# Stacks of queries and keys that land in the key tiles themselves, and TensorE's turning placed between the two lanes' scores

## The chip, the cores and the metric

One Trainium2 chip, eight cores, the same program on each with two of the sixteen sequences. The metric is device microseconds of the slowest core, the median of several executions. Engines: TensorE (PE, with its weight loads as PEld), VectorE (DVE), ScalarE (ACT), GpSimd (POOL), and SyncE (SP), which only issues transfers here.

## The reference, cut to what matters

Four residual stages run one after another: attention A, a mixture of experts, attention B, the mixture again. The change lies in attention B (x is 512 tokens by 128 features for each sequence):

```python
H, hd = 16, 8
q = (x @ Wq.T + bq).reshape(B, T, H, hd)         # k and v alike
scores = jnp.einsum('bqhd,bkhd->bhqk', q, k) * hd ** -0.5
scores = scores * jnp.exp(-alpha * abs(lag))     # a decay over the distance, no mask
attn = jax.nn.softmax(scores, axis=-1)
out = jnp.einsum('bhqk,bkhd->bqhd', attn, v).reshape(B, T, D) @ Wo.T + bo
```

## The kernel before, in words

A core works on two sequences, called lanes, with tensors of their own. Every engine's program is written out as a list of slots; lane 1 runs `OFFSET` = 4 slots behind lane 0, and in a slot an engine first serves lane 0, then lane 1. Semaphores tie the engines together.

Attention B has 64 units in a lane: 16 heads by 4 tiles of 128 queries. Four heads make a quad, and the two tiles of a half of the queries with the four heads of a quad are a group of 8 units; `unit_b` turns a unit's number into quad, head and tile. A unit passes these steps:

- score (TensorE, L1315): one product of 64 rows, 128 queries by 512 keys, into one of three PSUM banks that both lanes share (`single_banks`). Lane 0's and lane 1's scores of a slot always lie in opposite halves of TensorE's 128 rows.
- decay (VectorE, L969): times the decay, with the row maximum, PSUM to SBUF (`units`).
- shift (GpSimd, L454): maximum minus logit.
- turn (TensorE, L1330): eight transposes of 64 by 64, `LAG` = 3 slots after the score, into PSUM.
- exponential (ScalarE, L624): PSUM to SBUF (`probs_t`).
- once in 8 units of a lane, the values times the probabilities (TensorE, L1277, 32 products), which ScalarE keeps (L611); once in 16 units the turn of a quad's result (L1285) and its normalisation on VectorE (L948, L951).

A score unit is exact in float32 because query and key are split into a high and a low part: `qk_parts` holds high and low for the queries and for the keys, one feature to a row. For each quad `stack` (SP, L384) copies with eight transfers of 16 rows by 2 by 512 the four products' parts, high and low of either side, into a stack of 128 rows, queries into `q_stack` and keys into `k_stack`. In a half of 64 rows lie two heads. So the keys are then multiplied on GpSimd by a row mask that keeps one head of each half and zeroes the other (`pad_keys`, L435, two of 128 by 512 for each quad and lane), and the score's 64 rows read that padded tile, `k_pad`. `k_pad` holds attention A's keys before. SP issues the stacks in the order of `STACK_AT`; GpSimd's pads stand in its list after the slots that `PAD_AT` names.

On TensorE `both_b` writes a slot of both lanes as: the waits of both scores, both scores, the two turns, the rest (values, quad). A score waits for the bank that it takes: lane 0's for the decay of lane 1's unit two slots back, lane 1's for the decay of lane 0's unit one slot back.

```python
before = at - 2 + l
if 0 <= before - OFFSET * (1 - l) < UNITS:
    pe.wait_ge(decayed[1 - l], scored_before(1 - l, before + 1))
```

Of the kernel before, what the change touches and what calls it, by code (L numbers as in the profile page):

```python
# [19 lines left out]
P = 128  # L20
# [59 lines left out]
PAD_FIRST_AT = 10  # L80
PAD_AT = [10, 12]
GROUP_AT, KEEP_AT, TURN_AT, NORMALISE_AT = 1, 3, 4, 5
STACK_AT = [0, 5, 7, 23]
HALF_P = P // 2

HEAD_SLOTS = [8, PAD_FIRST_AT + 2]
# [15 lines left out]
def unit_b(n):  # L102

    quad, half, head, tile = n // (2 * GROUP), n // GROUP % 2, n // 2 % QUAD, n % 2
    return quad, head, 2 * half + tile


def hybrid_kernel(nc, x, wq_t, wk_t, wv, wo, bwq_t, bbq, bwk_t, bbk, bwv_t, bbv, bwo_t, bbo, alpha,
# [5 lines left out]
    with ctx:  # L114
# [22 lines left out]
        head_rows, pair_rows = sb("head_rows", [P, QUAD]), sb("pair_rows", [P, 2])  # L137
# [45 lines left out]
        q_stack, k_stack = [t[:, 0:QUADS, :] for t in parts], [t[:, QUADS:QUADS + 2, :] for t in parts]  # L183
        k_pad = sbs("k_pad", [P, K_SLOTS, SEQ], f32r)
# [58 lines left out]
        stacked, k_padded = [[sem(f"stacked{l}{g}") for g in range(QUADS)] for l in LANES], sems("k_padded")  # L243
# [100 lines left out]
        def _(sp):  # L344
# [10 lines left out]
            sp.dma_start(head_rows[:, :], c_head).then_inc(l_const, 16)  # L355
# [15 lines left out]
            def stack(l, g):  # L371

                if g == 0:

                    sp.wait_ge(halves_ready[l], 2)
                if g >= 2:

                    sp.wait_ge(k_padded[l], 2 * (g - 1))
                k_place = QUADS + g % 2
                for two in range(2):  # L380
                    feats = slice(ROW * g + 2 * HD * two, ROW * g + 2 * HD * two + 2 * HD)
                    for r in range(REPS):
                        first, q_half, k_half = HALF_P * two + 2 * HD * r, r // 2, 2 + r % 2
                        sp.dma_start(parts[l][first:first + 2 * HD, g:k_place + 1:k_place - g, :].bitcast(f32),  # L384
                                     qk_parts[l][feats, q_half:k_half + 1:k_half - q_half, :]).then_inc(stacked[l][g], 16)

# [14 lines left out]
        def _(pool):  # L401
# [23 lines left out]
            def pad_keys(l, g, which):  # L425

                if (g, which) == (0, 0):
                    pool.wait_ge(alpha_ready, 2)
                pool.wait_ge(stacked[l][g], 2 * REPS * 16)
                pad = 2 * g + which  # L430
                if pad >= K_SLOTS:

                    pool.wait_ge(sb_done[l], 2 * GROUP * (g - 2) + 2 * GROUP)
                hold(pool, pool_passed)
                nc.gpsimd.tensor_scalar(k_pad[l][:, pad % K_SLOTS, :], k_stack[l][:, g % 2, :].bitcast(f32), pair_rows[:, which:which + 1], 1.0,  # L435
                                        ALU.mult, ALU.mult).then_inc(k_padded[l], 1)
# [39 lines left out]
            def tail_a(l, k):  # L476
                if k == NORM_AT[A] + 1:
                    inverse_deviation(l, A, 1)

            def head_b(l, k):  # L480
                if k == 1:
                    inverse_deviation(l, B, 0)
                    pad_values(l)
                if k == 5:
                    second_input(l)
                if k >= PAD_FIRST_AT:
                    pad_keys(l, 0, k - PAD_FIRST_AT)

            def full_step_b(l, n):
                step_b(l, n)  # L490

                for which, at in enumerate(PAD_AT):
                    if n >= at and (n - at) % (2 * GROUP) == 0 and (n - at) // (2 * GROUP) + 1 < QUADS:
                        pad_keys(l, (n - at) // (2 * GROUP) + 1, which)
# [9 lines left out]
            run(head_a, step_a, tail_a, head_b, full_step_b, tail_b)  # L504
# [216 lines left out]
        def _(dve):  # L721
# [14 lines left out]
            def prepare_b():  # L736

                dve.wait_ge(l_const, 16 * 4)
                nc.vector.tensor_scalar(neg_alpha[:, :], neg_alpha[:, :], -1.0, None, ALU.mult).then_inc(alpha_ready, 1)
                nc.vector.tensor_tensor(pair_rows[:, :], head_rows[:, 0:2], head_rows[:, 2:4], ALU.add).then_inc(alpha_ready, 1)  # L740
# [308 lines left out]
        def _(pe):  # L1049
# [213 lines left out]
            def values_by_probs_b(l, r):  # L1263
# [11 lines left out]
                for j in range(TILES):  # L1275
                    for hh in range(QUAD):
                        mm = nc.tensor.matmul(shared_bank[ROW * hh:ROW * hh + ROW, HALF * half:HALF * half + HALF], v_b[l][:, j, QUAD * g + hh:QUAD * g + hh + 2, :].rearrange("p h c -> p (h c)"),  # L1277
                                              probs_tb[l][:, (QUAD * r + hh) % PT_SLOTS_B, j, :], start=(j == 0), stop=(j == TILES - 1))
# [9 lines left out]
            def scores_b(units):  # L1288

                for l, n in units:  # L1290
# [21 lines left out]
                for l, n in units:  # L1312
                    g, hh, i = unit_b(n)
                    rows = slice(HALF_P * (hh // 2), HALF_P * (hh // 2) + HALF_P)
                    nc.tensor.matmul(single_bank(l, n), q_stack[l][rows, g, P * i:P * i + P], k_pad[l][rows, (2 * g + hh % 2) % K_SLOTS, :],  # L1315
# [155 lines left out]
```

## Time and profile before

| | us |
|---|---|
| median of 3 runs | 413.79 (413.62 to 429.32) |
| the profiled execution's own time | 414.68 |
| its span on the slowest core (core 6) | 412.8 |
| the other cores' spans | 409.1 to 412.5 |

The span runs from the first to the last instruction of core 6; 1.9 us of the execution lie around it. Attention A ends near 186 us, the first mixture runs to about 230, attention B's scores from 244.7 to 366, and the second mixture to the end.

### The profile page before, as it was taken

What the parts mean: (1) busy time and instruction counts of PE and PEld (TensorE: products, weight loads), DVE (VectorE), ACT (ScalarE), POOL (GpSimd) and SP (SyncE); (2) the same over time, 40 slices, a digit from 0 to 9 for tenths busy, and PEclk for the clock granted to TensorE, in tenths of its full rate; (3) what the DMA queues carried; (4) which work ended last, traced back from release to release, by engine and by line L of the source; (5) the groups of instructions that cost most, each with busy time, mean ns of one, the idle gap of its engine ahead of it and who ended that gap; (6) DMA issues with size and microseconds to landing.
All of it is one profiled execution on the core that took longest, in us unless ns stands there. A gap on an engine that the chain in (4) does not pass through costs nothing. (4 is left out here: it accounts for less than half of the span.)

```text
span 412.8 us, 10761 instructions; the slowest of 8 cores (409.1 to 412.8 us)
## 1 busy us (share of the span) xinstructions
PE 343.0 (83%) x3700; PEld 257.1 (62%) x3700; DVE 248.1 (60%) x998; ACT 262.9 (64%) x700; POOL 184.1 (45%) x299
## 2 busy tenths in 40 slices
PE   1498898899889988999999826978878788787996
PEld 1365665666566656668989514656656666665885
DVE  2675655655565554531587836677777777735584
ACT  1358998999999999871166303566565665662364
POOL 1614444434444444440101518887897896740000
PEclk9996999999999999999999975599999999998699
DMA  7710000000000000000000066551000000000001
GB/s 176 208 41 2 2 1 2 2 2 2 1 2 2 4 2 2 0 3 2 2 0 2 0 97 102 97 91 30 2 2 2 2 4 2 2 2 2 1 2 51
DMA packets 11510, 9.80 MB, mean 24 GB/s; under 512 B 2848, under 2 KB 8896, under 8 KB 11456
## 3 DMA queue, kind: packets, MB, share of 16 engines
q1 hardware_dynamic: 10112, 8.25, 9.9%
q10 hardware_dynamic: 1344, 0.85, 0.8%
q8 instruction: 30, 0.49, 0.5%
q14 instruction: 24, 0.20, 0.1%
HBM read 4.38 MB, written 0.52 MB: 12 GB/s over the span
## 5 line engine op out<-in xcount | busy, mean ns | idle before, releaser
L445 POOL TENSOR_SCALAR units<-units,inverse_sum 128x128 f32<-128x128 f32 (+3 forms) x128 | 66.4, 532 | 98.2 <-DVE inverse_sum L881 98.0
L624 ACT ACTIVATE probs_t<-R 128x512 f32<-128x512 f32 x128 | 69.8, 596 | 58.9 <-PE R L1330 56.5
L454 POOL TENSOR_SCALAR units<-units,max_b 128x512 f32<-128x512 f32 x128 | 87.4, 695 | 25.8 <-DVE max_b L969 22.6
L892 DVE CUSTOM_DVE_ANT_0 units<-R,causal 128x128 f32<-128x128 f32 (+3 forms) x128 | 57.9, 485 | 61.9 <-issue 29.7
L584 ACT ACTIVATE units<-units,neg_max 128x128 f32<-128x128 f32 (+3 forms) x128 | 72.6, 574 | 5.4 <-DVE neg_max L892 5.3
L969 DVE CUSTOM_DVE_ANT_0 units<-R,decay 128x512 f32<-128x512 f32 x86 | 57.6, 688 | 24.1 <-issue 17.5
L1315 PE MATMUL R<-k_pad,parts 64*128 64x512 f32 x86 | 35.8, 536 | 20.5 <-DVE max_b L969 12.7
L571 ACT ACTIVATE probs_t<-R 128x128 f32<-128x128 f32 (+3 forms) x128 | 49.4, 444 | 5.0 <-PE R L1220 4.9
L1330 PEld LDWEIGHTS R<-ident,units 64*128 64x128 f32 x1024 | 47.4, 148 | 5.8 <-issue 2.0
L1201 PE MATMUL R<-k_pad,parts 64*128 64x384 f32 (+3 forms) x384 | 49.2, 351 | 0.6 <-ACT probs_t L571 0.5
L1330 PE MATMUL R<-ident,units 64*128 64x64 f32 x1024 | 47.9, 233 | 0.4 <-POOL units L454 0.2
L1220 PE MATMUL R<-ident,units 64*128 64x64 f32 x640 | 34.1, 228 | 12.6 <-DVE neg_max L892 10.0
L1220 PEld LDWEIGHTS R<-ident,units 64*128 64x128 f32 x640 | 28.8, 140 | 21.6 <-issue 14.9
L1173 PE MATMUL O<-probs_t,tokens 128*64 128x512 f32 (+3 forms) x256 | 38.0, 438 | 1.6 <-issue 1.6
L1201 PEld LDWEIGHTS R<-k_pad,parts 64*128 64x128 f32 x384 | 31.4, 190 | 11.5 <-issue 7.3
L969 DVE CUSTOM_DVE_ANT_0 units<-O,decay 128x512 f32<-128x512 f32 x42 | 28.9, 688 | 14.3 <-issue 14.3
L411 POOL TENSOR_TENSOR rstd<-var_eps,minus_half 128x4 f32<-128x4 f32 x8 | 8.2, 1026 | 62.4 <-DVE var_eps L774 62.4
L1277 PE MATMUL O<-probs_t,heads_a 128*32 128x256 f32 x512 | 31.3, 385 | 1.1 <-DVE tokens L951 0.8
L1315 PEld LDWEIGHTS R<-k_pad,parts 64*128 64x128 f32 x86 | 13.8, 201 | 28.9 <-issue 25.9
L1173 PEld LDWEIGHTS O<-probs_t,tokens 128*64 128x64 f32 x256 | 17.8, 136 | 19.7 <-issue 15.6
L1315 PE MATMUL O<-k_pad,parts 64*128 64x512 f32 x42 | 22.4, 534 | 7.6 <-DVE max_b L969 5.7
L584 ACT ACTIVATION_READ_ACCUMULATOR units<-units,neg_max 128x1 f32 x128 | 27.0, 211 | 0.0
(145 smaller groups left out, 594.1 us busy)
## 6 DMA issues: line engine op xcount, KB each, us to landing
parts<-heads_a SPq DMA_DIRECT2D x64, 64.0 KB, 2.4
heads_a<-in SPq DMA_DIRECT2D x2, 512.0 KB, 11.0
tokens<-in SPq DMA_DIRECT2D x2, 256.0 KB, 5.8
probs_t<-in ACTq DMA_DIRECT2D x2, 256.0 KB, 7.2
probs_t<-in SPq DMA_DIRECT2D x2, 256.0 KB, 9.4
wo_sb<-in SPq DMA_DIRECT2D x1, 512.0 KB, 13.4
out<-tokens SPq DMA_DIRECT2D x4, 128.0 KB, 1.9
decay<-in SPq DMA_DIRECT2D x1, 448.0 KB, 6.2
```

The source lines that it names most:

```text
L445: nc.gpsimd.tensor_scalar(probs_a[l][:, m % P_SLOTS[A], 0:cols], probs_a[l][:, m % P_SLOTS[A], 0:cols], inverse_sum[l][:, m:m + 1], 1.0, A ...
L454: nc.gpsimd.tensor_scalar(logits_b[l][:, m % P_SLOTS[B], :], logits_b[l][:, m % P_SLOTS[B], :], -1.0, max_b[l][:, m:m + 1], ALU.mult, ALU. ...
L571: nc.scalar.activation(probs_t[l][:, h % PT_SLOTS_A, 0:i + 1, P * i:P * i + P].rearrange("p j (a c) -> p a j c", a=2), turned_halves(l, A, ...
L584: nc.scalar.activation(probs_a[l][:, e % P_SLOTS[A], 0:cols], probs_a[l][:, e % P_SLOTS[A], 0:cols], ACT.Exp, scale=-1.0, bias=neg_max[l][ ...
L624: nc.scalar.activation(probs_tb[l][:, t // 2 % PT_SLOTS_B, :, P * (i % 2):P * (i % 2) + P].rearrange("p j (a c) -> p a j c", a=2), turned_ ...
L892: nc.vector.tensor_tensor_reduce(out=probs_a[l][:, n % P_SLOTS[A], 0:cols], in0=scores_bank(l, n)[:, 0:cols], in1=causal[:, SEQ - cols:SEQ ...
L969: nc.vector.tensor_tensor_reduce(out=logits_b[l][:, e % P_SLOTS[B], :], in0=single_bank(l, e), in1=decay[:, first:first + SEQ], scale=1.0, ...
L1173: mm = nc.tensor.matmul(O[l][DK * hh:DK * hh + DK, P * j:SEQ], v_a[l][:, j, DK * (h % V_HEADS):DK * (h % V_HEADS) + DK], probs_t[l][:, h % ...
L1201: mm = nc.tensor.matmul(scores_bank(l, n)[:, 0:cols], q[rows, slot, queries], k[rows, slot, 0:cols], start=(which == 0), stop=(which == 2))
L1220: mm = nc.tensor.transpose(to[:, half, HALF_P * j:HALF_P * j + HALF_P], of[rows, P * j:P * j + P], ident[rows, rows])
L1315: nc.tensor.matmul(single_bank(l, n), q_stack[l][rows, g, P * i:P * i + P], k_pad[l][rows, (2 * g + hh % 2) % K_SLOTS, :], start=True, sto ...
L1330: mm = nc.tensor.transpose(to[:, half, HALF_P * j:HALF_P * j + HALF_P], of[rows, P * j:P * j + P], ident[rows, rows])
```

## The change

The stacks are interleaved: the rows of the two pairs of a quad's heads no longer lie in blocks. Feature f (0 to 15) of a pair goes to row 8 f + 2 r + pair for the product r, so each transfer writes 16 rows that lie 8 apart. The keys of a pair land in a tile of `k_pad` of their own; its other rows stay zero. That zero is written once for each lane by a memset of 128 by 2048 on GpSimd at the end of attention A (`zero_keys`), and `pad_keys`, `k_stack`, the mask and its load are gone. `k_pad` now lies in `parts`, so that one transfer writes queries and keys. The heads of a quad are scored in the order 0, 2, 1, 3. The stacks of the third and fourth quad wait for the scores of the quad two before, and are issued later (slots 16 and 32 in place of 7 and 23). In `both_b` TensorE's order in a slot is now: lane 0's score, both turns, lane 1's score, the rest; each score is preceded by its own waits alone.

```diff
-PAD_FIRST_AT = 10
-PAD_AT = [10, 12]
+HEAD_ORDER = [0, 2, 1, 3]
-STACK_AT = [0, 5, 7, 23]
+STACK_AT = [0, 5, 16, 32]
-        parts = sbs("parts", [P, QUADS + 2, SEQ], f32r)
+        parts = sbs("parts", [P, QUADS + 2 + K_SLOTS, SEQ], f32r)
-        k_pad = sbs("k_pad", [P, K_SLOTS, SEQ], f32r)
+        q_stack, k_pad = [t[:, 0:QUADS, :] for t in parts], [t[:, QUADS + 2:, :] for t in parts]
...
                 if g == 0:
                     sp.wait_ge(halves_ready[l], 2)
+                    sp.wait_ge(keys_zeroed[l], 1)
                 if g >= 2:
-                    sp.wait_ge(k_padded[l], 2 * (g - 1))
+                    sp.wait_ge(sb_done[l], 2 * GROUP * (g - 1))
+                for r in range(REPS):
+                    for pair in range(2):
+                        first, k_place, q_half, k_half = 2 * r + pair, QUADS + 2 + 2 * (g % 2) + pair, r // 2, 2 + r % 2
+                        feats = slice(ROW * g + 2 * HD * pair, ROW * g + 2 * HD * pair + 2 * HD)
+                        sp.dma_start(parts[l][first:P:HD, g:k_place + 1:k_place - g, :].bitcast(f32),
                                      qk_parts[l][feats, q_half:k_half + 1:k_half - q_half, :]).then_inc(stacked[l][g], 16)
...
+            def zero_keys(l):
+                pool.wait_ge(sa_done[l], UNITS)
+                nc.gpsimd.memset(k_pad[l].bitcast(f32), 0.0).then_inc(keys_zeroed[l], 1)
             def tail_a(l, k):
+                if k == 1:
+                    zero_keys(l)
...
-                    if n % (2 * GROUP) in (0, 2):
-                        pe.wait_ge(k_padded[l], 2 * g + hh + 1)
...
             def both_b(n):
-                scores_b([(l, n[l]) for l in LANES if n[l] < UNITS])
+                scores_b([(0, n[0])] if n[0] < UNITS else [])
                 turn_lanes_b(dict(enumerate(n)), n[0])
+                scores_b([(1, n[1])] if n[1] < UNITS else [])
```

The first place is TensorE's list in the middle of attention B, four slots from one value product to the next. Before:

```order
L1277 MATMUL O<-probs_t,heads_a 32x256 x16
L1315 MATMUL O<-k_pad,parts 128x512
L1315 MATMUL R<-k_pad,parts 128x512
L1330 MATMUL R<-ident,units 128x64 x16
L1315 MATMUL R<-k_pad,parts 128x512
L1315 MATMUL O<-k_pad,parts 128x512
L1330 MATMUL R<-ident,units 128x64 x16
L1315 MATMUL R<-k_pad,parts 128x512 x2
L1330 MATMUL R<-ident,units 128x64 x16
```

The same engine and place in the changed kernel, where the score is L1289, the turn L1304 and the value product L1256:

```order
L1256 MATMUL O<-probs_t,heads_a 32x256 x16
L1289 MATMUL R<-parts 128x512
L1304 MATMUL R<-ident,units 128x64 x16
L1289 MATMUL O<-parts 128x512
L1289 MATMUL R<-parts 128x512
L1304 MATMUL R<-ident,units 128x64 x16
L1289 MATMUL R<-parts 128x512
L1289 MATMUL O<-parts 128x512
L1304 MATMUL R<-ident,units 128x64 x16
```

The second score of each slot moved behind the slot's sixteen transposes, where it meets the first score of the next slot; after a value product one score stands alone ahead of the transposes, and ahead of the next value product one stands alone behind them.

The second place is GpSimd's list at the end of attention A in the changed kernel: L432 is attention A's normalisation of a unit (L445 before), L423 the new memset.

```order
L432 TENSOR_SCALAR units<-units,inverse_sum 128x128
L432 TENSOR_SCALAR units<-units,inverse_sum 128x256
L432 TENSOR_SCALAR units<-units,inverse_sum 128x384
L423 MEMSET parts 128x2048
L432 TENSOR_SCALAR units<-units,inverse_sum 128x512
L423 MEMSET parts 128x2048
```

Before, the normalisation of 512 columns, lane 1's last unit, stood right behind that of 384; now lane 0's memset stands between them.

## Rows read from the trace of the kernel before

**Rows 1.** Stretches of attention B: busy time (instructions) of PE, PEld, DVE, ACT, POOL, then granted clock, transfers

```profile
244.00:266.00 22.00, 16.94 (x154) 12.56 (x158) 14.61 (x44) 8.00 (x15) 17.26 (x26) 0.50 0.62 101
266.00:357.00 91.00, 74.88 (x1306) 55.51 (x1300) 66.84 (x224) 56.37 (x110) 73.44 (x109) 1.00 0.10 18
```

**Rows 2.** Waits from 267 to 355 us: total, times, longest

```profile
PE R L1315 <- DVE max_b L969: 10.1, 20, 0.5
```

**Rows 3.** Timeline of TensorE: start, length, line, [idle before <- releaser]

```profile
302.90 1.93 PE L1277 MATMUL O<-probs_t,heads_a 128*32 128x256 f32 x32
304.76 0.50 PE L1315 MATMUL R<-k_pad,parts 64*128 64x512 f32 x2
...
307.78 0.47 PE L1315 MATMUL R<-k_pad,parts 64*128 64x512 f32 x1 [0.50 <-DVE max_b L969]
```

**Rows 4.** Timeline of VectorE in the same slots

```profile
305.43 0.69 DVE L969 CUSTOM_DVE_ANT_0 units<-R,decay 128x512 f32<-128x512 f32 x1 [1.50 <-issue]
...
306.93 0.69 DVE L969 CUSTOM_DVE_ANT_0 units<-O,decay 128x512 f32<-128x512 f32 x1 [0.19 <-issue]
...
307.55 0.69 DVE L969 CUSTOM_DVE_ANT_0 units<-R,decay 128x512 f32<-128x512 f32 x1
...
308.42 0.69 DVE L969 CUSTOM_DVE_ANT_0 units<-R,decay 128x512 f32<-128x512 f32 x1 [0.18 <-issue]
```

**Rows 5.** Timeline of GpSimd in the same slots

```profile
306.34 2.87 POOL L454 TENSOR_SCALAR units<-units,max_b 128x512 f32<-128x512 f32 x4 [0.53 <-DVE max_b L969]
```

**Rows 6.** Timeline of TensorE, a slot with a single score

```profile
361.19 0.50 PE L1315 MATMUL R<-k_pad,parts 64*128 64x512 f32 x1 [0.40 <-DVE max_b L969]
361.30 0.89 PE L1330 MATMUL R<-ident,units 64*128 64x64 f32 x16
362.11 1.93 PE L1277 MATMUL O<-probs_t,heads_a 128*32 128x256 f32 x32
```

**Rows 7.** Timeline of TensorE, first scores after four successive value products

```profile
275.12 0.50 PE L1315 MATMUL R<-k_pad,parts 64*128 64x512 f32 x1
...
282.42 0.51 PE L1315 MATMUL R<-k_pad,parts 64*128 64x512 f32 x2
...
289.82 0.50 PE L1315 MATMUL O<-k_pad,parts 64*128 64x512 f32 x1
...
297.48 0.49 PE L1315 MATMUL R<-k_pad,parts 64*128 64x512 f32 x1
```

**Rows 8.** Timeline, start of attention B: pads, first scores, later slots, first value product

```profile
243.75 1.36 POOL L435 TENSOR_SCALAR k_pad<-parts,pair_rows 128x512 fp32r<-128x512 f32 x2 [8.79 <-DMA parts<-heads_a]
...
244.70 0.76 PE L1315 MATMUL R<-k_pad,parts 64*128 64x512 f32 x1 [7.18 <-POOL k_pad L435]
...
249.78 0.76 PE L1315 MATMUL O<-k_pad,parts 64*128 64x512 f32 x1 [1.80 <-POOL k_pad L435]
...
251.57 0.79 PE L1315 MATMUL O<-k_pad,parts 64*128 64x512 f32 x1
...
256.93 0.79 PE L1315 MATMUL O<-k_pad,parts 64*128 64x512 f32 x1
257.49 1.09 PE L1330 MATMUL R<-ident,units 64*128 64x64 f32 x16
...
265.64 2.27 PE L1277 MATMUL O<-probs_t,heads_a 128*32 128x256 f32 x32
```

**Rows 9.** SP's stack transfers (length of an issue; first and last start); a load's issue

```profile
L384 SPq DMA_DIRECT2D parts<-heads_a x4: 592/592/596, 243.8 to 245.7; - x4
...
21.11 0.43 SPq L369 DMA_DIRECT2D bo_sb<-in  x1
```

**Rows 10.** Timeline, end of attention A on GpSimd and TensorE; then a memset of attention B

```profile
184.70 0.69 POOL L445 TENSOR_SCALAR units<-units,inverse_sum 128x512 f32<-128x512 f32 x1 [0.38 <-DVE inverse_sum L881]
...
184.87 1.04 PE L1220 MATMUL R<-ident,units 64*128 64x64 f32 x18
...
231.85 1.00 POOL L459 MEMSET heads_a<- 128x1088 f32 x1
```

More of the change, by code:

```diff
@@ L102, in unit_b @@
 def unit_b(n):
-    quad, half, head, tile = n // (2 * GROUP), n // GROUP % 2, n // 2 % QUAD, n % 2
+    quad, half, head, tile = n // (2 * GROUP), n // GROUP % 2, HEAD_ORDER[n // 2 % QUAD], n % 2
     return quad, head, 2 * half + tile
@@ L242, in hybrid_kernel @@
         qkb_psum, qkb_plain, qkb_hi, halves_ready = sems("qkb_psum"), sems("qkb_plain"), sems("qkb_hi"), sems("halves_ready")
-        stacked, k_padded = [[sem(f"stacked{l}{g}") for g in range(QUADS)] for l in LANES], sems("k_padded")
+        stacked, keys_zeroed = [[sem(f"stacked{l}{g}") for g in range(QUADS)] for l in LANES], sems("keys_zeroed")
         values_zeroed, values_padded = sems("values_zeroed"), sems("values_padded")
@@ L375, in stack @@
                     sp.wait_ge(halves_ready[l], 2)
+                    sp.wait_ge(keys_zeroed[l], 1)
                 if g >= 2:
-                    sp.wait_ge(k_padded[l], 2 * (g - 1))
[L379 to L384, printed above, removed]
+                    sp.wait_ge(sb_done[l], 2 * GROUP * (g - 1))
[4 more added lines that the diff above has]
+                        sp.dma_start(parts[l][first:P:HD, g:k_place + 1:k_place - g, :].bitcast(f32),
                                      qk_parts[l][feats, q_half:k_half + 1:k_half - q_half, :]).then_inc(stacked[l][g], 16)
@@ L423, in second_input @@
                                         ALU.add).then_inc(bo_added[l], 1)
[L425 to L436, printed above, removed]
+            def zero_keys(l):
+                pool.wait_ge(sa_done[l], UNITS)
+                nc.gpsimd.memset(k_pad[l].bitcast(f32), 0.0).then_inc(keys_zeroed[l], 1)
             def step_a(l, n):
@@ L485, in head_b @@
                     second_input(l)
[L486 to L494, printed above, removed]
             def tail_b(l, k):
@@ L502, in round_weights @@
                 nc.gpsimd.tensor_scalar(hi[:, :], raw, 1.0, 1.0, ALU.mult, ALU.mult).then_inc(weights_hi, 1)
-            run(head_a, step_a, tail_a, head_b, full_step_b, tail_b)
+            run(head_a, step_a, tail_a, head_b, step_b, tail_b)
         @block.scalar
@@ L1277, in values_by_probs_b @@
                         mm = nc.tensor.matmul(shared_bank[ROW * hh:ROW * hh + ROW, HALF * half:HALF * half + HALF], v_b[l][:, j, QUAD * g + hh:QUAD * g + hh + 2, :].rearrange("p h c -> p (h c)"),
-                                              probs_tb[l][:, (QUAD * r + hh) % PT_SLOTS_B, j, :], start=(j == 0), stop=(j == TILES - 1))
+                                              probs_tb[l][:, (QUAD * r + HEAD_ORDER.index(hh)) % PT_SLOTS_B, j, :], start=(j == 0), stop=(j == TILES - 1))
                 mm.then_inc(pvb_done[l], 1)
@@ L1311, in scores_b @@
                         pe.wait_ge(decayed[l], n - len(single_banks) + 1)
[L1312 to L1315, printed above, removed]
+                    rows = slice(HALF_P * (hh % 2), HALF_P * (hh % 2) + HALF_P)
+                    nc.tensor.matmul(single_bank(l, n), q_stack[l][rows, g, P * i:P * i + P], k_pad[l][rows, 2 * (g % 2) + hh // 2, :],
                                      start=True, stop=True).then_inc(sb_done[l], 1)
```

8 lines of the change are left out of this document (2 added, 6 removed).

## The prediction

> **What bounds the kernel now.** I went from the page's slices to the stretches, then to the waits of one stretch, then to the timelines of each engine over a few slots. Outside attention B the change touches two places only, so the stretches of attention B come first [rows 1]: from 244 to 266 us TensorE is granted half its clock, from 266 to 357 the full one. In the second stretch no engine is full: TensorE 75 of 91 us, GpSimd 73, VectorE 67. That is the picture of a loop of waits, and the list of waits says which: scores wait for the decay on VectorE, 0.5 us each time [rows 2].
>
> The timelines give the loop. A slot of two lanes takes 1.51 us: 304.76 to 307.78 is two of them [rows 3]. A pair of scores that starts at 307.78 lets its first decay start at 308.42, so score to decay is 0.64 us [rows 3, 4]. The decay that began at 306.93 lets the pair at 307.78 start, so decay to score is 0.85 us. 0.64 + 0.85 = 1.49: that is the slot. The cause is in the code: lane 1's score waits for lane 0's decay of the slot before, and lane 0's score, which needs only an older decay, stands behind the same waits. VectorE's two decays lie 0.62 apart (306.93, 307.55), so VectorE alone would need 1.24 a slot, and it sits idle 0.18 before each first decay [rows 4]. In one slot of four the value product follows; it holds TensorE for 1.86 us (302.90 to 304.76). Four slots then make a cycle: 7.30 us, or 7.40 and 7.66 where a quad's turn and normalisation of lane 0 or lane 1 fall into it [rows 7].
>
> **The change, part by part.**
>
> *TensorE's order in full-clock slots.* Lane 0's score no longer waits for the newest decay. I step one cycle from its first slot. A is lane 0's score, B lane 1's, a and b their decays, in us from the first score after a value product. B comes 0.92 after A, since one score and sixteen transposes took that (361.19 to 362.11) [rows 6]; A waits for the b two slots back plus 0.85, B for the a one slot back plus 0.85; a decay starts 0.64 after its score or 0.62 after the decay before it.
> Slot 1: A 0, a 0.64, B 0.92, b 1.56. Slot 2: A 0.92, a 2.18 (VectorE), B 1.84, b 2.80. Slot 3: A 2.41 (for the b at 1.56), a 3.42, B 3.33, b 4.04. Slot 4: A 3.65, a 4.66, B 4.57, b 5.28. Then the value product. B stands alone before it; a score alone costs between 0.11 (when the transposes behind it started) and 0.50 (its record) [rows 6]. I take 0.25, nearer the first, as the record includes a tail that later work overlaps. So the next cycle starts at 4.57 + 0.25 + 1.86 = 6.68, for 7.30: **0.62 less**.
> What could hold the turns, and now lane 1's score behind them? The shift starts 0.91 after its decay (305.43 to 306.34) and takes 0.72 (2.87 for four) [rows 4, 5]. Shifts queue in order; the b of slot 1 is shifted by 3.2, and slot 4 turns it at 3.76. The last of the cycle is shifted at about 7.5 and turned in the third slot of the next cycle after that. So GpSimd hides, with 0.5 us to spare.
> Twelve such cycles fill the second stretch's 91 us [rows 1]. Six carry a quad. Its turn (TensorE) and its normalisation (VectorE) fall on the two engines that make the new cycle, so its gain lies between 0 and 0.62; I take 0.25, below the middle, because in the old cycles the same work already cost 0.10 and 0.36 although both engines had room [rows 7]. Sum: 6 x 0.62 + 6 x 0.25 = 5.2, and 0.4 in the shorter cycle after them: **-5.6**.
>
> *The start of attention B.* The first stack lands at 243.75, where GpSimd's pad starts; the first score follows at 244.70 [rows 8]. Without the pad it starts at once, 0.9 earlier. Lane 1's stack is what matters: its eight transfers are issued right behind, 0.63 apart (243.8 to 245.7 is three intervals) [rows 9], so it lands at 243.75 + 8 x 0.63 = 248.8; before, the pad and a handover made that a score at 249.78 [rows 8], behind which lane 0's score and turns of that slot waited too. Now lane 0's are done by then, lane 1's score starts at 248.9 and with it the next slot, which began at 251.57. Stepping as above at the half clock (score to decay 0.93, since the record is 0.76 to 0.79 for 0.50), slot 8 starts at 253.9 for 256.93: 3.0 earlier. From there TensorE is full in either order: two scores and sixteen transposes take 256.93 to 258.58, 1.65, the old slot 1.78 [rows 8]. I count 0.1 back in each of four slots and 0.5 to 0.8 lost where slot 12's second score stands alone at half clock ahead of the value product. So 2.6 earlier at the end of that product: **-2.6**. The eight 0.69 us pads for each lane leave GpSimd, which is not waited for: nothing.
>
> *Transfers.* As many, of the same size; now each writes sixteen rows that lie 8 apart. Those of quads 2 and 3 go out sixteen slots before their use; a stack needs less than the 8.8 us for which GpSimd waited for the first [rows 8], some six slots: hidden. If that cover failed, TensorE would stand until they land. For the first two stacks I take issue and landing as they are.
>
> *GpSimd's memset.* It is a loss. Lane 0's stands before lane 1's last normalisation of attention A. That began at 184.70, 0.38 after GpSimd had come free [rows 10]. A memset of 1088 columns took 1.00; 2048 take 1.88 by that rate, at least 1.0 in any case. The normalisation moves from 184.70 to 184.32 + 1.88 = 186.2. TensorE was turning that very unit from about 185.5 in its run of eighteen, and every projection of attention A stands behind that turn in its list. Nothing later is idle long enough to take it up: **+1.5**. Lane 1's memset falls into idle time.
>
> Sum: -5.6 - 2.6 + 1.5 = **-6.7**. The profiled execution (414.68, of it span 412.8) would take 408.0; it lies 0.9 above the median, from which I forecast 413.79 - 6.7 = **407.1 us**.
>
> **The rivals.**
>
> 1. *The stack transfers get faster.* An issue now takes 0.592, a plain load's 0.43 [rows 9]; if the wider spread of rows brought it to that, pitch 0.47, lane 1's stack would land 16 x 0.16 = 2.6 earlier: 404.5. For it: 64 KB in 0.63 us is about 104 GB/s for every one of them. Against it: reading stays at sixteen neighbouring rows. The Trainium skill, "SBUF — State Buffer", section "Door 1: The DMA port swizzle", has sixteen neighbouring rows reach 4 of 16 ports and states 104 GB/s measured for them; by its formula the new rows reach 8. The trace agrees with that rate, but cannot tell the side that sets it.
>
> 2. *TensorE hardly waits.* If the latencies overlap more than the single rows show, a cycle sinks to TensorE's own work, 4 x 0.92 + 2 x 0.25 + 1.86 = 6.04. Twice the steady gain, 1.26 x 6 + 0.6 x 6 + 0.6 = 11.8: 401. Against it: VectorE's 0.62 pitch is the limit in slots 2 to 4.
>
> 3. *The order gives nothing.* The turns, with waits of their own for shift and exponential, now stand before lane 1's score; if they come late, that score comes late, and the cycle stays at 7.3. Then -2.6 + 1.5: 412.7. For it: GpSimd is busy 73 of 91 us [rows 1].
>
> 4. *Slower: the clock stays low in attention B.* It rose near 266, in the first value product, after 22 us at half speed [rows 1, 8]. If the new order keeps TensorE at half clock through more cycles, each costs about 10.8 (three slots of 1.67, then 1.55 + 0.5 + 3.7) for 6.68, so 4.1. Two such cycles turn the sum positive (415.3), three give 419.4. Against it: the new order makes TensorE stand less than the old one at every point of these slots.
>
> That the change does not do what it says: the lists show the order, so only rival 3 is left of that.
>
> **How the numbers follow.** Forecast 0.53, rival 1 0.12 (404.5), rival 2 0.15 (401), rival 3 0.15 (412.7), rival 4 0.05 (415 and more). The range reaches from 401.5, which leaves out half of rival 2, to 413, which takes in rival 3; what lies outside is rival 4, about half of rival 2 and a few per cent of misses of the bounds (a quad cycle with no gain is +1.5, a memset at 1.0 is -0.9, a lone score at 0.11 or 0.50 is -1.7 or +3 over twelve cycles). About 2% (8.3 us, at 405.5) is what a measurement of this kernel can tell from no change. Faster by more than that: rivals 1 and 2 for the most part and 0.08 of the forecast, together 0.32; slower 0.04; the rest 0.64.
>
> **What the new profile would show.** GpSimd's memset of 2048 columns at about 184.3 and 1.9 long, with TensorE idle about 1.5 just after. Near 247 (shifted by that) lane 0's scores start as the stack lands, and lane 1's five us later, with no wait for GpSimd. Value products about 6.7 apart, 7.1 with a quad, for 7.3 to 7.7; waits of the score for VectorE only in the third and fourth slot of a cycle; VectorE's decays 0.62 apart through three slots. I am wrong if the turns wait for GpSimd or ScalarE, if a score alone costs more than 0.5, if the clock rises at another point, or if the transfers' pitch changes.

## The result and the profile after

The changed kernel takes 399.47 us (median of 4 runs, 398.87 to 400.44) against 415.02 for the kernel before on the same chip (median of 4 runs): 0.9626 of its time, 95% interval 0.9607 to 0.9646. One of the four runs before took 429.32 us, in a slower state of the chip that the ratio leaves out. The change is 15.5 us less by the medians. I had forecast 6.7 less, and a range whose lower end was 401.5. The profiled execution takes 399.09 us, of it a span of 397.3 on its slowest core.

First the two stretches, as in [rows 1] (busy time and instructions of TensorE, its weight loads, VectorE, ScalarE, GpSimd, then the granted clock and the transfers):

```profile
245.00:260.00 15.00, 13.32 (x121) 10.27 (x122) 11.30 (x34) 5.78 (x11) 10.41 (x16) 0.52 0.62 103
260.00:344.00 84.00, 80.92 (x1344) 57.02 (x1341) 67.44 (x234) 55.92 (x114) 69.41 (x103) 1.00 0.17 29
```

The half-clock stretch is 15 us for 22, and in the second TensorE is busy 81 of 84 us where it was busy 75 of 91. Next the first full-clock cycle on TensorE (start, length, line, in brackets the idle time before). L1289 is a score, L1304 the turns, L1256 the value product, and O and R are tiles in PSUM; the scores come as lane 0, lane 1, lane 0 and so on:

```profile
263.87 0.50 PE L1289 MATMUL O<-parts 64*128 64x512 f32 x1
263.87 0.81 PE L1304 MATMUL R<-ident,units 64*128 64x64 f32 x13
264.49 0.47 PE L1289 MATMUL R<-parts 64*128 64x512 f32 x1
264.51 0.35 PE L1304 MATMUL R<-ident,units 64*128 64x64 f32 x3
264.68 0.47 PE L1289 MATMUL R<-parts 64*128 64x512 f32 x1
...
265.30 0.50 PE L1289 MATMUL O<-parts 64*128 64x512 f32 x1
...
265.91 0.50 PE L1289 MATMUL R<-parts 64*128 64x512 f32 x1
...
266.67 0.47 PE L1289 MATMUL R<-parts 64*128 64x512 f32 x1
...
267.23 0.47 PE L1289 MATMUL O<-parts 64*128 64x512 f32 x1
267.44 0.71 PE L1304 MATMUL R<-ident,units 64*128 64x64 f32 x15
267.96 0.47 PE L1289 MATMUL R<-parts 64*128 64x512 f32 x1
...
268.36 1.93 PE L1256 MATMUL O<-probs_t,heads_a 128*32 128x256 f32 x32
270.23 0.49 PE L1289 MATMUL R<-parts 64*128 64x512 f32 x1
```

Lane 1's score comes 0.62 to 0.76 after lane 0's (264.49, 265.30, 266.67, 267.96), not 0.92. The cycle is 270.23 - 263.87 = 6.36, for 7.28 to 7.30 in [rows 7] and 6.68 in my sum. VectorE in the same cycle:

```profile
264.54 0.69 DVE L948 CUSTOM_DVE_ANT_0 units<-O,decay 128x512 f32<-128x512 f32 x1 [1.30 <-issue]
265.16 0.69 DVE L948 CUSTOM_DVE_ANT_0 units<-R,decay 128x512 f32<-128x512 f32 x1
265.77 0.69 DVE L948 CUSTOM_DVE_ANT_0 units<-R,decay 128x512 f32<-128x512 f32 x1
266.38 0.69 DVE L948 CUSTOM_DVE_ANT_0 units<-O,decay 128x512 f32<-128x512 f32 x1
...
270.89 0.69 DVE L948 CUSTOM_DVE_ANT_0 units<-R,decay 128x512 f32<-128x512 f32 x1 [1.37 <-issue]
```

Eight decays run without a gap, 0.61 apart; the holes of 0.18 ahead of each slot [rows 4] are gone. Nearly all of VectorE's idle time of a normal cycle, 1.3 to 1.4, lies in one place, across the value product.

The start of attention B on TensorE, for [rows 8]:

```profile
245.91 0.76 PE L1289 MATMUL R<-parts 64*128 64x512 f32 x1 [6.24 <-DMA parts<-heads_a]
...
256.77 0.77 PE L1289 MATMUL R<-parts 64*128 64x512 f32 x1
257.08 1.09 PE L1304 MATMUL R<-ident,units 64*128 64x64 f32 x14
...
258.21 0.79 PE L1289 MATMUL O<-parts 64*128 64x512 f32 x1
...
259.60 0.49 PE L1289 MATMUL R<-parts 64*128 64x512 f32 x1
...
262.00 1.93 PE L1256 MATMUL O<-probs_t,heads_a 128*32 128x256 f32 x32
```

The scores wait for the stack's transfer itself and no more for GpSimd's pad. Half-clock slots take 1.44 and 1.39 (256.77, 258.21, 259.60) where the old one took 1.78. The value product runs at the full clock from its beginning; before, it began at the lower one. The clock rose within the second of these stretches:

```profile
244.00:259.00 15.00, 12.32 (x104) 9.27 (x105) 10.30 (x32) 5.07 (x10) 9.43 (x14) 0.50 0.63 103
259.00:260.00 1.00, 1.00 (x22) 1.00 (x20) 1.00 (x3) 0.71 (x3) 0.98 (x3) 0.73 0.59 107
```

Then GpSimd at the end of attention A, for [rows 10]:

```profile
184.56 0.58 POOL L432 TENSOR_SCALAR units<-units,inverse_sum 128x384 f32<-128x384 f32 x1 [3.22 <-DVE inverse_sum L860]
185.09 1.80 POOL L423 MEMSET parts<- 128x2048 f32 x1
186.87 0.69 POOL L432 TENSOR_SCALAR units<-units,inverse_sum 128x512 f32<-128x512 f32 x1
```

And the stack's transfers on SP, for [rows 9] (count; least, median and longest nanoseconds of an issue; first and last start):

```profile
L380 SPq DMA_DIRECT2D parts<-heads_a x9: 562/592/691, 238.7 to 244.0; - x9
```

The last normalisation starts 2.31 after the one ahead of it; where nothing stands between the two they are 0.97 apart (third experiment, below). An issue takes 592 ns, as before.

**Where the 15.5 us are**, from the timelines of the slowest cores (core 6 before, core 0 after) by the moments that both have:

| stretch | before | after | change | forecast |
|---|---|---|---|---|
| to the first score of attention B | 244.70 | 245.91 | +1.21 | +0.6 |
| from there to the first score after the first value product | 23.14 | 17.96 | -5.18 | -1.7 |
| the twelve cycles after it | 88.94 | 79.92 | -9.02 | -5.2 |
| to the last value product | 15.09 | 13.98 | -1.11 | -0.4 |
| to the end of the span | 40.93 | 39.53 | -1.40 | 0 |

The first line has 0.83 that this core was already late by in attention A, which the change doesn't touch, and the last line lies in the mixture behind attention B; both differ from core to core. The second and third line are 7.3 of the 8.8 us by which I missed.

### The profile page after: what moved, and what is told of

It is laid out like the page before. It is cut to its first block, busy times and chain, and to the rows that moved or that the text cites. A ratio compares the mean times of both kernels' runs of the same rounds, so it can differ in the third digit from the quotient of the medians.

```text
span 397.3 us, 10671 instructions; the slowest of 8 cores (392.0 to 397.3 us)
## 1 busy us (share of the span) xinstructions
PE 344.7 (87%) x3700; PEld 254.9 (64%) x3700; DVE 245.9 (62%) x997; ACT 260.3 (66%) x700; POOL 176.3 (44%) x285
## 3 DMA queue, kind: packets, MB, share of 16 engines
q1 hardware_dynamic: 9968, 8.25, 10.3%
## 4 chain that ended last, share of the span: by engine, by line
PE 66%; issue 10%; DVE 9%; ACT 7%; DMA 3%; SPq 2%; POOL 1%; DVEq 0%; ACTq 0%; POOLq 0%
PE R L1304 8%; PE O L1256 7%; PE O L1152 7%; PE R L1180 6%; PE R L1199 5%; PE O L1042 5%; PE R L1289 4%; PE O L1043 3%; PE O L1044 3%; PE R L1238 3%; DMA tokens<-in 3%; ACT units L564 3%; PE R L1042 2%; SPq L380 2%; PE O L1082 2%
## 5 line engine op out<-in xcount | busy, mean ns | idle before, releaser
L432 POOL TENSOR_SCALAR units<-units,inverse_sum 128x128 f32<-128x128 f32 (+3 forms) x128 | 66.3, 532 | 98.1 <-DVE inverse_sum L860 97.9
L604 ACT ACTIVATE probs_t<-R 128x512 f32<-128x512 f32 x128 | 68.5, 613 | 45.5 <-PE R L1304 45.5
L948 DVE CUSTOM_DVE_ANT_0 units<-R,decay 128x512 f32<-128x512 f32 x86 | 56.6, 687 | 17.9 <-issue 12.1
L1304 PE MATMUL R<-ident,units 64*128 64x64 f32 x1024 | 57.0, 234 | 0.7 <-ACT probs_t L604 0.5
L1304 PEld LDWEIGHTS R<-ident,units 64*128 64x128 f32 x1024 | 49.6, 145 | 5.3 <-issue 2.1
L1180 PE MATMUL R<-parts 64*128 64x384 f32 (+3 forms) x384 | 49.2, 351 | 0.6 <-ACT probs_t L551 0.5
L1289 PE MATMUL R<-parts 64*128 64x512 f32 x86 | 41.5, 518 | 8.3 <-DMA parts<-heads_a 6.8
L1199 PE MATMUL R<-ident,units 64*128 64x64 f32 x640 | 33.9, 227 | 13.6 <-DVE neg_max L871 9.0
L1199 PEld LDWEIGHTS R<-ident,units 64*128 64x128 f32 x640 | 28.6, 139 | 22.8 <-issue 15.7
L1180 PEld LDWEIGHTS R<-parts 64*128 64x128 f32 x384 | 31.5, 191 | 11.6 <-issue 7.4
L1256 PE MATMUL O<-probs_t,heads_a 128*32 128x256 f32 x512 | 31.0, 382 | 1.2 <-DVE tokens L930 1.2
L1289 PEld LDWEIGHTS R<-parts 64*128 64x128 f32 x86 | 17.1, 204 | 18.1 <-issue 11.0
L1256 PEld LDWEIGHTS O<-probs_t,heads_a 128*32 128x32 f32 x512 | 16.0, 109 | 12.2 <-issue 3.6
```

The source lines that it names most:

```text
L432: nc.gpsimd.tensor_scalar(probs_a[l][:, m % P_SLOTS[A], 0:cols], probs_a[l][:, m % P_SLOTS[A], 0:cols], inverse_sum[l][:, m:m + 1], 1.0, A ...
L604: nc.scalar.activation(probs_tb[l][:, t // 2 % PT_SLOTS_B, :, P * (i % 2):P * (i % 2) + P].rearrange("p j (a c) -> p a j c", a=2), turned_ ...
L948: nc.vector.tensor_tensor_reduce(out=logits_b[l][:, e % P_SLOTS[B], :], in0=single_bank(l, e), in1=decay[:, first:first + SEQ], scale=1.0, ...
L1180: mm = nc.tensor.matmul(scores_bank(l, n)[:, 0:cols], q[rows, slot, queries], k[rows, slot, 0:cols], start=(which == 0), stop=(which == 2))
L1199: mm = nc.tensor.transpose(to[:, half, HALF_P * j:HALF_P * j + HALF_P], of[rows, P * j:P * j + P], ident[rows, rows])
L1304: mm = nc.tensor.transpose(to[:, half, HALF_P * j:HALF_P * j + HALF_P], of[rows, P * j:P * j + P], ident[rows, rows])
```

## The experiments

Ratios are to the kernel before on the same chip in the same series (414.82 us in the first, 414.25 in the second, 415.27 in the third), so they stand beside the change's 0.9626.

**1 and 2. The stacks without the order, the order without the stacks.** `e1_old_order` is the changed kernel with this in `both_b` (and `scores_b` again with all its waits ahead of both scores):

```diff
-                scores_b([(0, n[0])] if n[0] < UNITS else [])
+                scores_b([(l, n[l]) for l in LANES if n[l] < UNITS])
                 turn_lanes_b(dict(enumerate(n)), n[0])
-                scores_b([(1, n[1])] if n[1] < UNITS else [])
```

> The changed kernel, but in a slot of attention B TensorE does both lanes' scores first, behind all their waits, and then both lanes' turns, as the kernel before did; stacks into the key tiles and the zeroing stay. Theory 1 (the order is nearly the whole gain, since lane 1's score, which reads the other half of the rows, slips in among lane 0's turns): normal cycles go back to 7.25 to 7.30 us, the clock rises past 262, and the kernel takes 412.5 to 415 against 415.0 before and 399.5 with the change. Rival A (the gain comes from the stacks: no pads on GpSimd, earlier scores): cycles of 6.3 to 6.7, at most 406.

`e2_order_alone` is the kernel before with the opposite edit in `both_b`, and nothing else.

> The kernel before, with nothing changed but the order in a slot of attention B: lane 0's score, both turns, lane 1's score. The pads on GpSimd and their handover stay, the zeroing of the key tiles is not there. Theory 1: normal cycles of 6.3 to 6.4 us as in the changed kernel (6.4 to 6.8 where a pad falls into it, since GpSimd then has 6.1 us of work a cycle), the clock rises by 260, and the kernel takes 400 to 405. Rival A: cycles of 6.7 and more, 408 to 413.

The first measured 414.74 us, ratio 1.0006 (0.9988 to 1.0025): nothing is left. The second measured 399.13, ratio 0.9623 (0.9587 to 0.9659), a little under the 400 to 405 that I had expected: everything is there. Rival A is dead. On the first one's TensorE the slot is as before, 304.79 to 306.31, a pair of scores that waits 0.52 for a decay:

```profile
304.79 0.50 PE L1291 MATMUL R<-parts 64*128 64x512 f32 x2
...
306.31 0.46 PE L1291 MATMUL O<-parts 64*128 64x512 f32 x1 [0.52 <-DVE max_b L948]
306.31 0.50 PE L1291 MATMUL R<-parts 64*128 64x512 f32 x1
```

With the order alone, the first scores after the product read as in the changed kernel, from the old pads (a cycle of 269.52 - 263.16 = 6.36):

```profile
263.16 0.50 PE L1315 MATMUL O<-k_pad,parts 64*128 64x512 f32 x1
...
263.78 0.47 PE L1315 MATMUL R<-k_pad,parts 64*128 64x512 f32 x1
...
269.52 0.50 PE L1315 MATMUL R<-k_pad,parts 64*128 64x512 f32 x1
```

The same holds for the start. From the first score to the first one behind the first value product, the median of eight cores is 23.11 us before, 23.05 with the stacks alone, 18.15 with the order alone, 17.62 with both. And the time from attention A's last normalisation on GpSimd to the first score is 59.94 before and with the order alone, 58.99 with the stacks: the pads' 0.95. So the stacks bring 0.95, the zeroing costs 1.34 (third experiment), and without the order they come to nothing that shows.

**3. The zeroing later.**

```diff
-                if k == 1:
+                if k == ZERO_AT[l]:          # ZERO_AT = [2, 1]
                     zero_keys(l)
```

> The changed kernel, but lane 0's zeroing of the key tiles stands behind lane 1's last normalisation of attention A on GpSimd instead of ahead of it. If that zeroing holds TensorE's last turn of attention A, as its place in the trace says (normalisation at 186.87 for 184.70 before, of which 0.83 was there already): 1.2 to 1.5 us less than the changed kernel, 398.0 to 398.3. If something later was idle long enough to hide it: no change, 399.5. If the zeroing now delays the stack instead: not below 399.5.

It took 397.05 us, ratio 0.9559 (0.9526 to 0.9593), below what I had expected, and with the ninth kernel the fastest of all. The last normalisation now follows the one before it by 0.97, not 2.31, on each of the eight cores; the two zeroings stand behind it:

```profile
183.80 0.58 POOL L433 TENSOR_SCALAR units<-units,inverse_sum 128x384 f32<-128x384 f32 x1 [3.23 <-DVE inverse_sum L861]
184.77 0.69 POOL L433 TENSOR_SCALAR units<-units,inverse_sum 128x512 f32<-128x512 f32 x1 [0.39 <-DVE inverse_sum L861]
185.40 3.55 POOL L424 MEMSET parts<- 128x2048 f32 x2
```

1.34 us is therefore what the zeroing cost at that place. The whole fell by 2.4 in the medians; by the two intervals (0.0067 of 415, give or take 0.004) that is 1.1 to 4.4, which holds 1.34 and doesn't settle whether there is more.

**4. Both scores from the same half of the rows.**

```diff
-HEAD_ORDER = [0, 2, 1, 3]
+HEAD_ORDER = [0, 1, 2, 3]
```

> The changed kernel with the heads of a quad in the order 0, 1, 2, 3 in place of 0, 2, 1, 3, so that the scores of the two lanes in one slot read the same half of the rows (two heads apart) and not opposite halves; the work is the same. Theory 1 (the two halves of the rows run nearly as streams of their own, which is why lane 1's score came 0.62 to 0.76 us after lane 0's and not 0.92): lane 1's score 0.85 to 0.95 after lane 0's, normal cycles of 6.6 to 6.8 us, 403 to 406 in all. Rival B (the halves do not matter, TensorE takes everything in order and I only read 0.92 from the wrong place): 0.62 to 0.76 as now, cycles of 6.3, 399.5.

401.35 us, ratio 0.9665 (0.9631 to 0.9699), normal cycles 6.50 to 6.57: about half of what theory 1 said, and not nothing, as rival B said. The interval of the ratio touches the change's, but on each of the eight cores normal cycles are 0.14 to 0.21 longer. The second score is recorded 0.68 after the first for 0.62 (266.91 and 267.59). Its decay, on VectorE, starts 0.78 behind the first one's instead of 0.61:

```profile
267.58 0.69 DVE L948 CUSTOM_DVE_ANT_0 units<-R,decay 128x512 f32<-128x512 f32 x1 [1.42 <-issue]
268.36 0.69 DVE L948 CUSTOM_DVE_ANT_0 units<-O,decay 128x512 f32<-128x512 f32 x1
268.98 0.69 DVE L948 CUSTOM_DVE_ANT_0 units<-R,decay 128x512 f32<-128x512 f32 x1
```

So one hole of 0.17 comes back into VectorE's row, and the cycle is longer by that (6.50 for 6.33). Of the 0.17 the later start is 0.06; the rest lies between the score's start and its decay. Which half the second score reads is worth a half of my miss. The rest of it is in the next section.

**5. The new order through the first value product only.**

```diff
+                if n[0] > 12:
+                    scores_b([(l, n[l]) for l in LANES if n[l] < UNITS])
+                    turn_lanes_b(dict(enumerate(n)), n[0])
+                else:
+                    scores_b([(0, n[0])] if n[0] < UNITS else [])
...
```

> The changed kernel with its new order only through the slot of the first value product of attention B; from the next slot on TensorE again does both scores and then both turns. Theory 1, now in two terms (the new order at the start makes the clock rise some 9 us earlier and brings 6 us, the twelve full-clock cycles bring 9 us): the clock rises at 254 to 259, cycles are 7.28 to 7.30 and 7.4 to 7.66, and the kernel takes 399.5 + 9.0 = 407.5 to 409.5. Rival C (the early rise comes from how the stacks lie in a run, or the clock would have fallen again with the old order): 412 to 415, or a granted clock under 1.00 between 265 and 350.

408.68 us, ratio 0.9868 (0.9836 to 0.9900). The start is that of the changed kernel (17.46, median of eight cores), the cycles behind the first (7.65) are the old ones (7.28 and 7.29, and 7.40 and 7.65 with a quad), and the clock stays up:

```profile
262.00:350.00 88.00, 71.47 (x1262) 53.72 (x1261) 66.53 (x222) 55.49 (x108) 64.93 (x96) 1.00 0.16 26
```

The two terms are separate and add up: between this kernel and the changed one lie 9.2 us by the medians and 10.0 by the ratios, for the 9.0 of the cycles in the table.

**6, 7, 8. The value product cut in two, moved, and cut with the later zeroing.** These test what limits the new cycle. In the sixth, `rest_b` issues `j` = 0, 1 of the product in its slot and `j` = 2, 3 in the next (`values_by_probs_b` then takes the range of `j`, not shown):

```diff
-                    if m % GROUP == GROUP_AT and m > GROUP:
-                        values_by_probs_b(l, m // GROUP - 1)
+                    if m % GROUP in (GROUP_AT, GROUP_AT + 1) and m > GROUP:
+                        part = m % GROUP - GROUP_AT
+                        values_by_probs_b(l, m // GROUP - 1, range(2 * part, 2 * part + 2))
```

> The changed kernel with each value product cut in two: its first eight matmuls at the end of the slot where all sixteen stood, the other eight at the end of the next slot. Theory 1 (in the new order VectorE's decays, 0.61 apart, set the pace of the slots, and the 1.9 us of the value product stand outside because VectorE has at most two decays in hand when it starts and then idles 1.3 us a cycle): the two halves of 0.95 each run beside decays in hand, VectorE idles 0.3 to 1.0 a cycle, normal cycles of 5.7 to 6.0 us, 392 to 396 in all. Rival D (TensorE or GpSimd is full, so that what is cut out of one slot is paid in the next): cycles of 6.3 as now, 399.5; if a second start of the product costs more than it saves, 401.

In the seventh `rest_b` puts the product into a list, and `both_b` of the next slot takes it out (cut):

```diff
+                held = sorted(late)
                 scores_b([(0, n[0])] if n[0] < UNITS else [])
+                while late:
+                    values_by_probs_b(*late.pop())
+                if held:
+                    scores_b([(1, n[1])] if n[1] < UNITS else [])
                 turn_lanes_b(dict(enumerate(n)), n[0])
-                scores_b([(1, n[1])] if n[1] < UNITS else [])
+                if not held:
+                    scores_b([(1, n[1])] if n[1] < UNITS else [])
```

> The changed kernel with each value product moved whole behind lane 0's score of the next slot, with lane 1's score right after it and both turns last in that slot. Theory 1: VectorE then has nearly three decays (1.85 us) in hand when the product starts, idles about 1.0 instead of 1.3 us, and normal cycles take 5.9 to 6.1 us: 394 to 397. Rival D: 6.3, 399.5. If the late turns hold the next slot's score or GpSimd: 6.4 to 6.7, 400 to 404.

The eighth has the edits of the third and the sixth.

> The two halves of the value product as in the split kernel, and lane 0's zeroing behind lane 1's last normalisation. If both hold and have nothing to do with each other: the split kernel's time less 1.3 to 2.4 us, 390 to 394.5; by rival D 397 to 398.

They took 401.71 (ratio 0.9707, 0.9679 to 0.9735), 399.30 (0.9663, 0.9610 to 0.9716) and 399.07 us (0.9642, 0.9613 to 0.9672). The eighth lies 2.6 below the sixth, so that the later zeroing gives its part there too, but it lies above even rival D's 397 to 398, and neither beats the changed kernel by what was expected. My expectation for the split was wrong and rival D right, with its extra: in the slots that carry a half TensorE's records leave no gap. One such slot of the sixth kernel:

```profile
288.77 1.17 PE L1258 MATMUL O<-probs_t,heads_a 128*32 128x256 f32 x16 [0.53 <-DVE tokens L930]
289.88 0.49 PE L1292 MATMUL R<-parts 64*128 64x512 f32 x1
...
290.49 0.47 PE L1292 MATMUL O<-parts 64*128 64x512 f32 x1
...
290.89 1.07 PE L1258 MATMUL O<-probs_t,heads_a 128*32 128x256 f32 x16
```

It takes 2.12, of which 0.40 lies between lane 1's score and the product's start. The whole product pays that once a cycle, the halves twice, and VectorE idles 0.70 behind each half. ScalarE, which refills the buffers that the product reads, also waits for its later end. In the list of waits from 268 to 340 us (total, times, longest) that is 15.8 us in eleven waits:

```profile
ACT probs_t L604 <- PE O L1258: 15.8, 11, 2.8
```

In the seventh VectorE did idle only 0.98 behind the product, as I had said:

```profile
290.53 0.69 DVE L948 CUSTOM_DVE_ANT_0 units<-O,decay 128x512 f32<-128x512 f32 x1 [0.98 <-issue]
```

But the turns that were put off then came close together, and on TensorE some of them waited for ScalarE. Normal cycles took 6.50 to 6.56, the third of the cases that I had named, though in all (399.3) it cost less than I gave for it:

```profile
292.17 0.71 PE L1304 MATMUL R<-ident,units 64*128 64x64 f32 x16 [0.38 <-ACT probs_t L604]
```

**9. A quad's copy, turn and normalisation one slot earlier**, with the later zeroing:

```diff
-GROUP_AT, KEEP_AT, TURN_AT, NORMALISE_AT = 1, 3, 4, 5
+GROUP_AT, KEEP_AT, TURN_AT, NORMALISE_AT = 1, 2, 3, 4
```

> The changed kernel with lane 0's zeroing behind lane 1's last normalisation, and with the copy, the turn and the normalisation of a quad each one slot earlier (slots 2, 3, 4 behind the value product's group in place of 3, 4, 5). Theory 1: the quad cycles are long because the turn and the normalisation come so late that the next value product waits for them (0.53 us in a lane-1 quad cycle of the split kernel); a slot earlier that wait goes, lane-1 quad cycles fall from 7.17 to 6.7 to 6.9 and lane-0 ones stay near 6.74: 6 x 0.2 = 1 to 2 us less than the kernel with the late zeroing, 395 to 396. Rival E (a quad costs what its own work takes on TensorE and VectorE, wherever it stands): cycles 6.74 and 7.17, 397.

396.93 us, ratio 0.9564 (0.9537 to 0.9591), no different from the third kernel. The lane-1 quad cycle fell to 6.89, as theory 1 said, and the lane-0 one rose from 6.74 to 6.93, so that the pair keeps nearly its sum (13.82 for 13.91): rival E, nearly. Normal cycles fell too, to 6.26 to 6.30. On its slowest core the twelve cycles take 79.1 us, for 80.0 on the third kernel's, so that some 0.9 of the 1 to 2 that I had expected is in the trace; the intervals of the two ratios are too wide to show it. ScalarE now waits in its copy for the product, 12.6 us in twelve waits (the list of waits from 268 to 344 us), where that list of the changed kernel has none:

```profile
ACT probs_t L592 <- PE O L1257: 12.6, 12, 1.4
```

**10. One more copy on VectorE behind each decay.**

```diff
                                                    accum_out=max_b[l][:, e:e + 1]).then_inc(decayed[l], 1)
+                    nc.vector.tensor_copy(spare[:, (2 * e + l) % 8, :], decay[:, 0:P])
```

> The changed kernel with one added copy of 128x128 on VectorE behind every decay of attention B (0.14 to 0.2 us each by estimate, from the 0.42 of a 128x512 cast). Theory 1 (in the new order VectorE sets the pace of the slots): seven of eight copies lengthen a cycle, normal cycles go from 6.33 to 7.3 to 7.7 us, and the kernel takes 410 to 418. Rival F (the chain from score to decay to score sets it, with VectorE free in between as in the kernel before): the copies fall into gaps, cycles stay under 6.7, at most 405.

409.09 us, ratio 0.9864 (0.9812 to 0.9915). On VectorE decays now lie 0.74 to 0.84 apart:

```profile
273.28 0.69 DVE L949 CUSTOM_DVE_ANT_0 units<-R,decay 128x512 f32<-128x512 f32 x1 [0.46 <-issue]
274.04 0.68 DVE L949 CUSTOM_DVE_ANT_0 units<-O,decay 128x512 f32<-128x512 f32 x1
274.88 0.68 DVE L949 CUSTOM_DVE_ANT_0 units<-R,decay 128x512 f32<-128x512 f32 x1
```

Normal cycles are 6.87 to 6.94, between both expectations: of seven lengthened pitches (0.17 each, 1.2) about half arrives; in the lane-1 quad cycles (8.19 for 7.17) it is 1.0, which I have not worked out. So, in a normal cycle, neither "VectorE sets the pace of all eight" nor "VectorE has room" holds. What holds is a chain in which some three pitches stand; it is worked out next.

## Why the prediction was wrong, step by step

**The steady cycle: the right chain, and one term of it mis-sized.** The step that failed is "B comes 0.92 after A, since one score and sixteen transposes took that". The row behind it [rows 6] ends in a *value product*, which reads all 128 rows and starts 0.92 after the score ahead of the sixteen turns. In the old pair slots it does so too: 0.93, from the score below to the product at 302.90 [rows 3].

```profile
301.97 0.47 PE L1315 MATMUL R<-k_pad,parts 64*128 64x512 f32 x1 [0.49 <-DVE max_b L969]
```

Lane 1's *score* reads 64 rows. In the changed kernel it starts 0.62 to 0.76 after lane 0's, with the same sixteen turns between, and 0.68 where both read the same half (fourth experiment). I had read how long a different instruction waits. Whether it is the 128 rows, its own weights or its own waits that make the product come later, no run separates.

What that changes is one hole in VectorE's row. In my stepping lane 1's first decay came at 1.56, 0.30 after VectorE was free; in the trace it follows at once, because its score is there in time. The chain of a normal cycle is then: first score to first decay 0.67, three more decays at 0.61, 0.85 from the fourth decay to lane 0's last score (266.38 to 267.23), 1.13 from there to the value product, 1.87 for the product. The sum is 6.35; measured, 6.32 to 6.36, and once 6.42. The 0.85 and the 1.87 (there 1.86) are the ones of my prediction, and for 1.13 I had 1.17 (0.92 + 0.25). The other 0.30 of the 0.33 miss is the hole.

The experiments bear this out. With both scores in one half of the rows, a hole of 0.17 comes back and the cycle is 6.50: the halves explain about half of the miss, and the rest is the row that I misread. With VectorE's pitch at 0.78 the chain gives 0.67 + 3 x 0.78 + 0.85 + 1.13 + 1.87 = 6.86; measured 6.87 to 6.94, though two terms trade a little there (0.74 and 1.33 for 0.85 and 1.13). The chain holds three pitches, which is why a longer decay costs a normal cycle three times and not seven. The Trainium skill, "TensorE: Matmul & The Clock Gate", section "Part 3: Packing small matmuls — row/col tiling", has matmuls at different row positions of the array overlap, with starts some 4 ns apart. The trace agrees: the two scores of the old pair start at the same recorded time (306.31), in opposite halves. Putting the two lanes' scores into one half, with the turns between them, costs the 0.17.

**Quads: the right deduction, in part by luck.** I took 0.37 off the gain where a quad falls into a cycle (0.25 for 0.62). Measured against the normal cycle's 0.95, the gain is 7.40 - 6.74 = 0.66 and 7.66 - 7.17 = 0.49: 0.29 and 0.46 less. But the 0.25 was a choice between two bounds and no stepping, and the 0.66 lies beyond the upper one, 0.62, since the base was too small.

**The start of attention B: the right sign, a third of the size.** The pad's 0.9 was 0.95. Behind the first score I had 1.7, and the median of eight cores fell by 5.5. I had called lane 1's *stack* what matters, with lane 0's score and turns no longer standing behind its score. With the stacks alone nothing came (23.05 for 23.11), with the order alone 5.0. Two steps failed. A half-clock slot was put at 1.65, from two scores and sixteen turns in a row [rows 8]. From slot 8 on it takes 1.24 to 1.44: behind the pair the turns start after 0.56 (256.93 to 257.49), behind lane 0's lone score after 0.31 (256.77 to 257.08). And I let the clock rise in the first value product, though "if the clock rises at another point" was one of my signs of being wrong. In the changed kernel it rises before the product: on the eight cores at 261.2 to 266.8 before and at 254.1 to 259.5 after, read off rows of one microsecond like those above; at 253.1 to 258.2 with the order alone, and on six of eight cores at 263 to 267 with the stacks alone. From the first score of attention B that is 13.9 to 23.5 us later on the sixteen cores with the old order, and 10.3 to 13.7 on the sixteen with the new one. So it is the order that brings the earlier rise. How much of the 5.5 it carries was not isolated. One core of the first experiment, where the clock rose 14 us after the first score, takes 21.3 us from that score to the end of the product; the changed kernel's slowest core, where it rose 13.6 after, takes 17.96; the first experiment's median is 23.05. That puts some 3.3 on the order itself and some 1.8 on the clock, from one pair of cores. Two more cores with the old order, one of the kernel before and one with the stacks alone, saw the rise 17.5 and 17.6 us after the first score, and take 21.8 both: that agrees.

**The zeroing: right.** I had +1.5 and said that nothing hides it; it is 1.34 on GpSimd, by the third experiment, and the whole kernel falls by at least 1.1 when it goes.

**Transfers unchanged: right,** and rival 1 with its 404.5 falls: an issue still takes 592 ns, and a transfer lands 2.4 us after it, as before. By the formula of the Trainium skill, "SBUF — State Buffer", section "Door 1: The DMA port swizzle", the new rows reach eight ports for four, an estimate worked out from the row numbers. No gain from that shows in this case's traces.

**The rivals.** The time lies nearest to rival 2 (401), but that rival's reason does not hold: it had TensorE's own work as the limit, 6.04 a cycle, and VectorE's pitch against it. The pitch is in the chain three times, a longer one lengthens the cycle (tenth experiment), and the cycle ends at 6.35. Rivals 3 and 4 are dead: turns did not hold lane 1's score in any place that the lists of waits show, and the clock rose earlier, not later. I had put bounds on the lone score's 0.25 and none on the row's 0.92; everything that could make a cycle shorter than its stepping had 0.15.

**Open:** the last two lines of the table (1.1 and 1.4 us). Of the first, 0.3 is the cycle behind the twelve (6.87 for 7.20); the rest lies in lane 1's last slots, which have the same order of scores. The second lies in code that the change does not touch, and goes with the clock: from the start of the last value product to the end the eight cores take 38.6 to 41.0 us before and 37.2 to 40.9 after. The mean granted clock there is 0.87 on the core of 40.93 (before) and on one of 40.73 (after), 0.90 on the core of 39.53, and 1.00 on one of 37.22. Why it falls there on some cores and not on others, no run shows.

## What to carry to other kernels

When a duration between two instructions is lifted out of a trace, check that the instruction that ends it is of the same kind as the one it will stand for: here, behind a score and sixteen turns, a 128-row product started after 0.92 and a 64-row score after 0.62 to 0.76. Step a cycle of two engines with each term written out, since one hole early in it is worth as much as a whole wait, and then test the chain by lengthening one engine: it says how often that engine's time stands in it (here three times in a normal cycle). Of a change with two parts, try each alone; here the part with the longer diff was worth nothing, and a zeroing that it brought cost 1.3 us until it was put one step later.

## What the runs showed of the hardware

TensorE's records do not start strictly in the order of the list: lane 1's score, issued behind sixteen turns, is recorded at 264.49 and the last three of them at 264.51. In the fourth kernel, where it reads the same half as lane 0's, it is so too (267.59, and two turns at 267.61). The Trainium skill, "TensorE: Matmul & The Clock Gate", section "Part 3: Packing small matmuls — row/col tiling", has matmuls start and end in order. These records, 0.02 apart, say otherwise of the starts, and the measurement decides here.

The value product, over 128 rows, starts 0.40 to 0.41 after a 64-row score that stands alone ahead of it, with the lanes' scores in opposite halves of the rows (267.96 to 268.36) and in the same half (271.13 to 271.54, fourth kernel).

GpSimd zeroes 128x2048 in 1.80 us, a little under the 1.88 that I had worked out from its 1.00 for 128x1088 [rows 10].
